# Set-up of a two-layer graph kernel rebuilt: how the weights' scales are found, who converts the weights, and when

## The chip, the cores and the metric

The kernel runs on one NeuronCore of a Trainium2 chip. The metric is the device time of one execution in microseconds (us). Lower is better.

## What is computed

128 graphs of 128 nodes with 384 features pass two attention layers, each behind a layer norm and a ReLU and each added to its input.

```python
h = jnp.maximum(_layernorm(x, axis=-1), 0.0)
x = x + _L0_gnn_ref(h, adj, W, b, w_src, w_dst, H_w, H_b)   # 12 heads of 32, gated
h = jnp.maximum(_layernorm(x, axis=-1), 0.0)
x = x + _L1_gnn_ref(h, Wq, bq, Wk, bk, Wv, bv, Wf, bf, adj)  # 6 heads of 64
```

The first layer projects h with W and takes its tanh. It forms scores from two vectors (w_src, w_dst), and masks and normalises them. It then averages the projected features (plus b, then ELU) and mixes the result with h by a gate sigmoid(h H_w' + H_b). The second layer is ordinary masked attention with Wq, Wk, Wv and an output projection Wf with biases. All six weights are 384x384.

## The kernel before

An item is one graph. A software pipeline of NB + 9 = 137 steps runs over 128 items. In step t each engine runs its own `body(t)`, a hand-ordered list of pieces for items t, t-1, ..., t-9: the first layer's norm of item t, its projection (PE `project`, L643 to L649, called at L704) and gate (L723), scores of item t-1, softmax of t-2 and t-3, the second layer of t-4 to t-8, the store of t-9. Engines meet through one semaphore per kind of piece (`after`), and through those of the DMAs (`loaded`). In the trace of the kernel before, the projection of item 0 is the first matmul of L645.

**Split weights.** Matmuls run in float16 with each operand split in a high and a low part: `whi` and `wlo` [128, 6, 3, 384]. Three products of the parts make one projection of 9 matmuls. For the parts to fit, each weight m is multiplied by a power of two, `scl[:, m]`, found from its largest absolute value. `inv` and `fac` undo the factors later. Column 8 (S_DS) of `scl` is for `w_ds`, the two score vectors on all partitions, and columns 6 and 7 (V0, V1) for the two values.

**Set-up before.** SyncE issues 14 loads (L198 to L203): the six weights, 576 KB each, into tiles of the pipeline that are not in use yet (`w32`), then b, w_dst, w_src on all partitions, then the other biases. The first block of adj (L209), a second one (L214) and the first x tiles (L217) follow. GpSimd fills constants (L262 to L283). VectorE takes the maximum of each weight per partition (L435 to L445) and spreads the bias bv (L447). GpSimd takes the maximum over partitions (L285). VectorE then forms scales in a chain of small instructions, each of which waits for the one ahead (`chain`, L450 to L472), and both parts of all six weights, 384x3 columns at a time (L473 to L475). TensorE multiplies bv with the unconverted Wf in float32 (L633 to L635), and VectorE adds the result to the bias of the output (L479). That instruction raises `weights_done`. GpSimd, ScalarE, TensorE and VectorE itself wait for it (L286, L337, L636, L480) before step 0.

**The first item's way.** Its order is: VectorE statistics (L490, L509, L522), GpSimd power (L292), VectorE `nmr` (L537), ScalarE ReLU (L371) and the cast to the high part (L390), GpSimd low part (L307), a transposing DMA on SyncE (L227), TensorE projection (L704), ScalarE tanh `th` (L362), VectorE `ths`, sums and the source and destination columns `sdn` (L551 to L600), TensorE transpose of those (L656), ScalarE copy `sdT` (L408), three small DMAs (L233), score matmuls (L711, L713), and ScalarE `lk` (L376, L378).

**Order on an engine.** ScalarE's last piece of step 1 that runs is the `sdT` copy. VectorE's is the last `sdn` column (L600). ScalarE runs the ReLU of item t behind the tanh of item t-1. Every engine takes its own list strictly in order.

## Time and profile before

| | us |
|---|---|
| median of 3 runs | 1921.86 (1921.81 to 1921.94) |
| the profiled execution, its own time | 1918.69 |
| its span in the trace | 1916.7 |
| TensorE busy (share of the span) | 1839.5 (96%) |
| ScalarE busy | 1776.0 (93%) |
| VectorE busy | 1708.4 (89%) |
| GpSimd busy | 1303.4 (68%) |
| first projection matmul starts | 48.83 |

The span counts from the first instruction of the trace. The execution's own time is 1.99 us longer. Numbers of L are lines of the kernel before. Engines: PE is TensorE's matmul, DVE VectorE, ACT ScalarE, POOL GpSimd, SPq SyncE's queue of DMA issues.

### The profile page before, as it was taken

Reading aid. Unit: us, or ns where it says so; the run is one execution under the profiler, and the core shown is the slowest. Engines: PE = TensorE matmul, PEld = TensorE weight load, DVE = VectorE, ACT = ScalarE, POOL = GpSimd, SP = SyncE. Lnnn points to the kernel's source line nnn. Section 1 sums busy time; section 2 is a strip of 40 time slices with the busy share of each in tenths; the row PEclk is TensorE's granted clock in tenths of the full one; section 3 lists DMA queues with packets and bytes.
Section 4 is the critical chain, followed back from the end, with each engine's and each line's share of the span. In section 5 each row is a group of like instructions: output and inputs, shape, how many; then the busy total and the mean of one; then the engine's idle time right before and its main releaser. Section 6 shows DMA issues by size and latency. Waiting matters only on the chain.

```text
span 1916.7 us, 54557 instructions
## 1 busy us (share of the span) xinstructions
PE 1839.5 (96%) x21126; PEld 1373.7 (72%) x21126; DVE 1708.4 (89%) x4013; ACT 1776.0 (93%) x4353; POOL 1303.4 (68%) x1567
## 2 busy tenths in 40 slices
PE   0689999999999999999999999999999999999998
PEld 0267777777777777777777777777777777777776
DVE  6699999999999999999999999999999999999984
ACT  0699999999999999999999999999999999999993
POOL 3467676776777776767767767767677677677662
PEclk7799999999999999999999999999999999999999
DMA  3366666766667666667666666676666766667753
GB/s 108 73 119 123 133 123 128 133 118 134 129 123 134 125 129 132 122 128 131 121 130 133 123 132 126 127 135 117 133 129 121 134 128 126 131 123 127 132 106 74
DMA packets 753889, 237.31 MB, mean 124 GB/s; under 512 B 717536, under 2 KB 752864, under 8 KB 753632
## 3 DMA queue, kind: packets, MB, share of 16 engines
q1 hardware_dynamic: 753632, 233.83, 64.1%
q8 instruction: 168, 2.75, 0.6%
q14 instruction: 89, 0.73, 0.1%
HBM read 31.61 MB, written 25.17 MB: 30 GB/s over the span
## 4 chain that ended last, share of the span: by engine, by line
PE 92%; DVE 3%; ACT 2%; DMA 2%; issue 1%; POOL 1%; SPq 0%; POOLq 0%; DVEq 0%; ACTq 0%
PE ps L645 14%; PE ps L648 13%; PE ps L646 13%; PE ps L682 9%; PE ps L698 6%; PE ps L711 4%; PE ps L750 4%; PE ps L667 3%; PE ps L664 3%; PE ps L661 3%; PE ps L740 3%; PE ps L743 3%; PE ps L737 3%; PE ps L695 2%; PE ps L713 2%; PE ps L640 2%
## 5 line engine op out<-in xcount | busy, mean ns | idle before, releaser
L300 POOL TENSOR_TENSOR eh<-fexp,hq 128x384 f32<-128x384 f32 x128 | 208.7, 1630 | 228.7 <-DVE fexp L546 228.7
L344 ACT ACTIVATE lk<-lk,mx 128x128 f32<-128x128 f32 x1024 | 312.2, 394 | 0.0
L645 PE MATMUL ps<-whi,h0T 128*128 128x384 f16 x768 | 253.9, 331 | 35.2 <-DMA h0T<-h0n 35.2
L646 PE MATMUL ps<-wlo,h0T 128*128 128x384 f16 x768 | 252.5, 329 | 0.0
L307 POOL TENSOR_TENSOR h0n<-h,h0n 128x384 f16<-128x384 f32 x128 | 117.3, 916 | 192.8 <-ACT h0n L390 192.8
L385 ACT ACTIVATE p<-ps,mx 128x128 f32<-128x128 f32 x768 | 211.8, 389 | 1.7 <-DVE mx L533 1.7
L494 DVE SCALAR_TENSOR_TENSOR qkT<-ps,inv,qkb 128x768 f32<-128x768 f32 x128 | 130.2, 1017 | 86.9 <-PE ps L667 86.9
L682 PE MATMUL ps<-vp,p1T 128*128 128x65 f32 x1536 | 196.1, 277 | 0.9 <-ACT p1T L412 0.9
L682 PEld LDWEIGHTS ps<-vp,p1T 128*128 128x128 f32 x1536 | 181.3, 192 | 1.3 <-ACT p1T L412 1.1
L400 ACT ACTIVATE lk<-lk,mx 128x128 f32<-128x128 f32 x512 | 169.2, 449 | 4.6 <-DVE mx L580 4.6
L648 PE MATMUL ps<-whi,h0T 128*128 128x384 f16 x768 | 169.0, 330 | 0.0
L542 DVE TENSOR_TENSOR p0n<-lk,p0n 128x1024 f16<-128x1024 f32 x128 | 155.7, 1216 | 1.4 <-ACT p0n L353 1.2
L610 DVE TENSOR_REDUCE mx<-lk 128x8 f32<-128x1024 f32 x128 | 154.1, 1204 | 0.0
L292 POOL TENSOR_TENSOR rstd<-ve,mhalf 128x1 f32<-128x1 f32 x128 | 70.2, 548 | 122.6 <-DVE ve L522 122.6
L327 POOL TENSOR_TENSOR p0m<-lk,p0m 128x512 f16<-128x512 f32 x128 | 148.8, 1163 | 0.0
L645 PEld LDWEIGHTS ps<-whi,h0T 128*128 128x128 f16 x768 | 75.4, 98 | 95.3 <-issue 32.0
L378 ACT ACTIVATE lk<-ps,inv 128x1024 f32<-128x1024 f32 x128 | 141.9, 1109 | 0.0
L353 ACT CAST p0n<-lk 128x1024 f16<-128x1024 f32 x128 | 134.0, 1047 | 0.1
L551 DVE TENSOR_TENSOR ths<-th,w_ds 128x768 f32<-128x768 f32 x128 | 122.2, 955 | 9.7 <-ACT th L362 9.7
L737 PE MATMUL ps<-h1T,whi 128*128 128x128 f16 x1152 | 127.0, 219 | 2.7 <-ACT lk L378 2.7
L645 PE MATMUL ps<-whi,cxT 128*128 128x384 f16 x384 | 124.9, 326 | 4.3 <-DMA cxT<-cxn 4.3
L325 POOL TENSOR_TENSOR xh<-xin,hq 128x384 f32<-128x384 f32 x128 | 128.5, 1004 | 0.0
(156 smaller groups left out, 6738.1 us busy)
## 6 DMA issues: line engine op xcount, KB each, us to landing
xin<-in_x SPq DMA_DIRECT2D x128, 192.0 KB, 2.9
out_x<-res SPq DMA_DIRECT2D x128, 192.0 KB, 2.3
rows_d<-sdT SPq DMA_DIRECT2D x384, 2.0 KB
adj<-in_adj SPq DMA_DIRECT2D x16, 128.0 KB, 2.3
h0T<-h0n SPq DMA_TRANSPOSE x128, 2.7
p0Tb<-p0m SPq DMA_TRANSPOSE x128, 3.3
p0Ta<-p0n SPq DMA_TRANSPOSE x128, 4.6
h1T<-h1n SPq DMA_TRANSPOSE x128, 2.9
```

The source lines that it names most:

```text
L300: nc.gpsimd.tensor_tensor(eh[:, g % 2, :], fexp[:, g % 2, :], hq[:, g % 4, :], ALU.subtract).then_inc(s["eh"], 1)
L327: nc.gpsimd.tensor_tensor(p0m[:, g % 2, 1], lk[:, g % 3, 2 * AB:A, :], p0m[:, g % 2, 0], ALU.subtract).then_inc(s["p0Tb_lo"], 1)
L344: last = nc.scalar.activation(lk[:, g % 3, h, :], lk[:, g % 3, h, :], ACT.Exp, bias=mx0[:, g % 2, h:h + 1])
L385: last = nc.scalar.activation(p1[:, g % 2, n, m, :], bank(B_S + n)[:, m, :], ACT.Exp, bias=mx1[:, g % 2, n, m:m + 1])
L400: last = nc.scalar.activation(lk[:, g % 3, h, :], lk[:, g % 3, h, :], ACT.Exp, bias=mx0[:, g % 2, h:h + 1])
L542: nc.vector.tensor_tensor(p0n[:, g % 2, 1], lk[:, g % 3, 0:2 * AB, :], p0n[:, g % 2, 0], ALU.subtract).then_inc(s["p0Ta_lo"], 1)
L610: nc.vector.tensor_reduce(mx0[:, g % 2, 0:2 * AB], lk[:, g % 3, 0:2 * AB, :], AX_X, ALU.max, negate=True).then_inc(s["mx0a"], 1)
L645: mm(dst, xT[:, 0, c, :], whi[:, w, c, :], start=(c == 0), stop=False)
L646: mm(dst, xT[:, 0, c, :], wlo[:, w, c, :], start=False, stop=False)
L648: last = mm(dst, xT[:, 1, c, :], whi[:, w, c, :], start=False, stop=(c == KC - 1))
L682: last = mm(ps[:, B_PV1, h * (DH + 1):(h + 1) * (DH + 1)], p1T[:, g % 2, h % 2, h // 2, :], vp[:, g % 3, h, :], start=True, stop=True)
L737: mm(ps[:, B_QK + 0, m * N:(m + 1) * N], whi[:, W_Q, k, m * P:(m + 1) * P], h1T[:, g % 2, 0, k, :], start=(k == 0), stop=False)
```

## The change

- Loads are issued in another order: b, W, w_dst, w_src, and then the other five weights and the biases.
- GpSimd makes the float32 identity `ident` first, and small constant tiles (`floors`, `tops`, `itops`, `ones`), ten memsets more in all, with two more waits of its own. Its all-partition maximum and its wait for the weights go. It waits for the bias (`bias_done`) in step 3.
- VectorE takes b's maximum first, then the six weights', then that of `w_ds`, and five small instructions make `wall`. TensorE turns `wall` into 9 rows. VectorE reduces each to one number, cuts it to a power of two and lays it on a diagonal. TensorE multiplies a tile of ones with that, which spreads the nine numbers to all partitions, and VectorE makes `scl` and `inv` by one reciprocal and two products. This part, `scales()`, stands behind VectorE's step 0.
- The high parts are made by ScalarE, 384 columns at a time, and the low parts by VectorE behind it: W_H and W_G (six high and six low parts), and `w_ds` by one instruction of ScalarE, between steps 0 and 1, and the other four weights, 12 high and 12 low, between steps 1 and 2. ScalarE has 3 + 1 + 3 instructions ahead of its step 1 and 12 ahead of its step 2, and VectorE 6 behind its step 0 and 12 behind its step 1.
- The float32 product of bv and Wf moves ahead of TensorE's step 1, and the sum with the output bias to the end of VectorE's step 1.
- TensorE waits for W_H's low part ahead of step 0, for W_G's ahead of step 1 and for all ahead of step 4; ScalarE for all ahead of step 4.

```diff
-            for m in (ident, identb, identh, rows_d, sdn):
+            nc.gpsimd.memset(ident[:], 0.0).then_inc(consts_set, 1)
...
-            pool.wait_ge(maxima_done, 1)
-            nc.gpsimd.partition_all_reduce(wall[:], wmax[:], P, RMAX).then_inc(maxima_spread, 1)
-            pool.wait_ge(weights_done, 1)
+                if t == 3:
+                    pool.wait_ge(bias_done, 1)
...
-            act.wait_ge(weights_done, 1)
+            def weight(m, c):
+                nc.scalar.mul(whi[:, m, c, :], w32(m)[:, c, :], scl[:, m:m + 1]).then_inc(whi_done, 1)
...
+                if t == 1:
+                    act.wait_ge(scales_set, 1)
+                    for c in range(KC):
+                        weight(W_H, c)
+                    nc.scalar.mul(w_ds[:].rearrange("p k n -> p (k n)"), w_ds[:].rearrange("p k n -> p (k n)"),
+                                  scl[:, S_DS:S_DS + 1]).then_inc(w_ds_scaled, 1)
+                    for c in range(KC):
+                        weight(W_G, c)
+                if t == 2:
+                    for m in (W_Q, W_K, W_V, W_F):
+                        for c in range(KC):
+                            weight(m, c)
+                if t == 4:
+                    act.wait_ge(wlo_done, 6 * KC)
                 body(t)
...
+            def scales():
+                nonlocal count
+                dve.wait_ge(maxima_turned, 1)
+                chain(nc.vector.tensor_reduce(wcol[:], turned, AX_X, ALU.max))
+                chain(ts(wcol[:].bitcast(I32), wcol[:].bitcast(I32), 0x7F800000, None, ALU.bitwise_and))
+                ts(wdiag[:], ident[0:9, 0:9], wcol[:], None, ALU.mult).then_inc(scale_diag, 1)
+                dve.wait_ge(scale_spread, 1)
+                nc.vector.reciprocal(scl[:], spread)
+                chain(tt(inv[:], spread, itops[:], ALU.mult))
+                tt(scl[:], scl[:], tops[:], ALU.mult).then_inc(scales_set, 1)
...
+            def weight(m, k):
+                for c in range(KC):
+                    dve.wait_ge(whi_done, KC * k + c + 1)
+                    stt(wlo[:, m, c, :], w32(m)[:, c, :], scl[:, m:m + 1], whi[:, m, c, :], ALU.mult,
+                        ALU.subtract).then_inc(wlo_done, 1)
...
+                if t == 0:
+                    scales()
+                    weight(W_H, 0)
+                    weight(W_G, 1)
+                    dve.wait_ge(w_ds_scaled, 1)
+                    dve.wait_ge(w_loaded[9], 16)
+                    nc.vector.tensor_copy(bvb, bvc[:].unsqueeze(2).to_broadcast([P, KC, P])).then_inc(bv_spread, 1)
...
+                if t == 1:
+                    for k, m in enumerate((W_Q, W_K, W_V, W_F)):
+                        weight(m, k + 2)
+                    dve.wait_ge(w_loaded[10], 16)
+                    dve.wait_ge(bv_mm, 1)
+                    stt(bfr[:], bfr[:], -1.0, ps[:, 2, 0:D], ALU.add, ALU.add).then_inc(bias_done, 1)
...
+            pe.wait_ge(maxima_done, 1)
+            nc.tensor.transpose(turned, wall[:], ident[:]).then_inc(maxima_turned, 1)
+            pe.wait_ge(scale_diag, 1)
+            mm(spread, ones[:], wdiag[:], start=True, stop=True).then_inc(scale_spread, 1)
             for t in range(STEPS):
+                if t == 0:
+                    pe.wait_ge(wlo_done, KC)
+                if t == 1:
+                    pe.wait_ge(setup_pool, 24)
+                    pe.wait_ge(wlo_done, 2 * KC)
+                    pe.wait_ge(bv_spread, 1)
+                    for c in range(KC):
+                        last = mm(ps[:, 2, 0:D], bvb[:, c, :], w32(W_F)[:, c, :], start=(c == 0), stop=(c == KC - 1))
+                    last.then_inc(bv_mm, 1)
+                if t == 4:
+                    pe.wait_ge(wlo_done, 6 * KC)
                 body(t)
```

## Rows read from the trace of the kernel before

**Rows 1.** The page, part 1: busy time, share of the span and instructions.

```profile
PE 1839.5 (96%) x21126; PEld 1373.7 (72%) x21126; DVE 1708.4 (89%) x4013; ACT 1776.0 (93%) x4353; POOL 1303.4 (68%) x1567
```

**Rows 2.** Busy time of a middle stretch; then waits, 140 to 1850 us (total, times, longest).

```profile
400.00:800.00 400.00, 400.00 (x4657) 301.03 (x4654) 365.93 (x869) 389.12 (x956) 283.80 (x339) 1.00 0.67 127
...
ACT th L362 <- PE ps L648: 44.1, 119, 0.4
```

**Rows 3.** Timeline of set-up: start us, length us, engine, line, operation, count [idle before].

```profile
12.49 1.35 DVE L437 TENSOR_REDUCE wmax<-qkT 128x1 f32<-128x1152 f32 x1
...
15.29 0.95 DVE L444 TENSOR_REDUCE wmax<-w_ds 128x1 f32<-128x768 f32 x1 [0.80 <-DMA w_ds<-in_w_src]
...
20.61 0.42 POOL L285 PARTITION_ALL_REDUCE wall<-wmax  x1 [5.79 <-issue]
...
25.80 0.82 DVE L474 TENSOR_SCALAR whi<-lk,scl 128x1152 f16<-128x1152 f32 x1
26.65 1.42 DVE L475 SCALAR_TENSOR_TENSOR wlo<-lk,scl,whi 128x1152 f16<-128x1152 f32 x1
...
39.64 0.55 DVE L479 SCALAR_TENSOR_TENSOR bfr<-bfr,ps 128x384 f32<-128x384 f32 x1
```

**Rows 4.** Issue of the first two x loads (timeline); landing of the first (DMA view).

```profile
10.68 2.49 SPq L217 DMA_DIRECT2D xin<-in_x  x2
...
xin<-in_x SPq DMA_DIRECT2D x1, 192.0 KB, 7.7
```

**Rows 5.** Timeline, from step 0 to the first projection.

```profile
40.23 0.56 DVE L490 BATCH_NORM_STATS2 bst<-xin 128x6 f32<-128x384 f32 x1
...
41.35 0.60 POOL L292 TENSOR_TENSOR rstd<-ve,mhalf 128x1 f32<-128x1 f32 x1 [20.32 <-DVE ve L522]
...
42.28 1.28 ACT L371 ACT_TABLE_LOAD   x1 [42.28 <-DVE nmr L537]
...
48.83 0.48 PE L645 MATMUL ps<-whi,h0T 128*128 128x384 f16 x1 [27.84 <-DMA h0T<-h0n]
```

**Rows 6.** Timeline of steps 1 and 2.

```profile
51.90 0.58 ACT L362 ACTIVATE th<-ps,inv 128x384 f32<-128x384 f32 x1 [7.07 <-PE ps L648]
...
53.11 0.51 ACT L390 CAST h0n<-h 128x384 f16<-128x384 f32 x1
...
55.66 0.17 DVE L600 TENSOR_TENSOR sdn<-sd,sdn 128x12 f16<-128x12 f32 x1
...
56.28 0.27 ACT L408 COPY sdT<-ps 120x128 f16<-120x128 f16 x1 [2.66 <-PE ps L656]
...
57.38 0.21 DVE L537 TENSOR_SCALAR nmr<-mv,rstd 128x1 f32<-128x1 f32 x1 [0.67 <-POOL rstd L292]
57.43 0.50 PE L645 MATMUL ps<-whi,h0T 128*128 128x384 f16 x1 [1.19 <-DMA h0T<-h0n]
...
61.14 0.96 DVE L551 TENSOR_TENSOR ths<-th,w_ds 128x768 f32<-128x768 f32 x1 [3.55 <-ACT th L362]
...
62.36 0.69 ACT L376 ACTIVATE lk<-ps,inv 128x512 f32<-128x512 f32 x1 [0.66 <-PE ps L713]
```

**Rows 7.** ScalarE's timeline in step 6: two neighbours of 384 columns.

```profile
95.33 0.60 ACT L358 ACTIVATE fexp<-feat,neg 128x384 f32<-128x384 f32 x1
95.83 0.56 ACT L362 ACTIVATE th<-ps,inv 128x384 f32<-128x384 f32 x1
```

**Rows 8.** The bias product; TensorE by stretch: us, PE busy (x), granted clock, DMA share, GB/s.

```profile
16.81 4.18 PE L634 MATMUL ps<-qkT,gb 128*128 128x384 f32 x6 [16.81 <-DVE gb L447]
...
20.00:21.00 1.00, 0.98 (x2) 1.00 0.00 0
...
25.00:26.00 1.00, 0.00 (x0) 0.53 0.00 0
...
52.00:53.00 1.00, 0.00 (x0) 0.81 0.00 0
...
62.00:63.00 1.00, 1.00 (x7) 0.70 0.00 0
```

More of the change, by code:

```diff
@@ L59, in program @@
         wall = sb("wall", [P, 9])
+        floors = sb("floors", [P, 9])
+        tops = sb("tops", [P, 9])
+        itops = sb("itops", [P, 9])
+        ones = sb("ones", [9, P])
+        wcol = sb("wcol", [9, 1])
+        wdiag = sb("wdiag", [9, 9])
         scl = sb("scl", [P, 9])
@@ L143, in program @@
         src_ones = sdn[:, :, 0:96].rearrange("p i (r m) -> p i r m", m=32)[:, :, :, 2 * A:2 * A + 2]
+        turned = ps[0:9, 3, 0:P]
+        spread = ps[:, 3, P:P + 9]
         def w32(m):
@@ L196, in on_rows @@
                 return v.rearrange("(o n) -> o n", o=1).to_broadcast([rows, v.shape[0]])
-            for n, (dst, src) in enumerate([
-                    (w32(W_H), W), (w32(W_G), HwT), (w32(W_Q), Wq), (w32(W_K), Wk), (w32(W_V), Wv), (w32(W_F), Wf),
-                    (b0r[:], on_rows(b, P)), (w_ds[:, 0, :], on_rows(w_dst, P)), (w_ds[:, 1, :], on_rows(w_src, P)),
-                    (bvc[:], bv), (bfr[:], on_rows(bf, P)), (hbr[:], on_rows(H_b, P)),
-                    (qkb[:, 0, :], bq), (qkb[:, 1, :], bk)]):
+            for n, dst, src in (
+                    (6, b0r[:], on_rows(b, P)), (W_H, w32(W_H), W), (7, w_ds[:, 0, :], on_rows(w_dst, P)),
+                    (8, w_ds[:, 1, :], on_rows(w_src, P)), (W_G, w32(W_G), HwT), (W_Q, w32(W_Q), Wq), (W_K, w32(W_K), Wk),
+                    (W_V, w32(W_V), Wv), (W_F, w32(W_F), Wf), (9, bvc[:], bv), (10, bfr[:], on_rows(bf, P)),
+                    (11, hbr[:], on_rows(H_b, P)), (12, qkb[:, 0, :], bq), (13, qkb[:, 1, :], bk)):
                 sp.dma_start(dst, src).then_inc(w_loaded[n], 16)
@@ L270, in _ @@
             nc.gpsimd.memset(vp[:], 1.0).then_inc(setup_pool, 1)
[L271 to L273 removed]
+            pool.wait_ge(setup_pool, 10)
+            count = 10
+            for m in (identb, identh):
                 nc.gpsimd.affine_select(out=m[:], in_=m[:], compare_op=ALU.not_equal, fill=1.0, base=0,
@@ L446, in _ @@
-            dve.wait_ge(w_loaded[9], 16)
-            nc.vector.tensor_copy(bvb, bvc[:].unsqueeze(2).to_broadcast([P, KC, P])).then_inc(bv_spread, 1)
-            dve.wait_ge(maxima_spread, 1)
-            for dst, src in ((V0, W_H), (V1, W_V), (W_Q, W_K)):
-                chain(tt(wall[:, dst:dst + 1], wall[:, dst:dst + 1], wall[:, src:src + 1], ALU.max))
-            chain(nc.vector.tensor_copy(wall[:, W_K:W_K + 1], wall[:, W_Q:W_Q + 1]))
-            chain(ts(wall[:], wall[:], 1e-30, None, ALU.max))
@@ L467, in _ @@
-            chain(ts(b0r[:], b0r[:], scl[:, V0:V0 + 1], None, ALU.mult))
-            chain(ts(w_ds[:].rearrange("p k n -> p (k n)"), w_ds[:].rearrange("p k n -> p (k n)"), scl[:, S_DS:S_DS + 1],
-                     None, ALU.mult))
-            dve.wait_ge(w_loaded[12], 16)
-            dve.wait_ge(w_loaded[13], 16)
-            chain(ts(qkb[:, 0, :], qkb[:, 0, :], SCALE, None, ALU.mult))
-            for m in range(6):
-                chain(ts(whi[:, m], w32(m), scl[:, m:m + 1], None, ALU.mult))
-                chain(stt(wlo[:, m], w32(m), scl[:, m:m + 1], whi[:, m], ALU.mult, ALU.subtract))
@@ L476, in _ @@
-            dve.wait_ge(w_loaded[10], 16)
-            dve.wait_ge(w_loaded[11], 16)
-            dve.wait_ge(bv_mm, 1)
-            stt(bfr[:], bfr[:], -1.0, ps[:, 0, 0:D], ALU.add, ALU.add).then_inc(weights_done, 1)
-            dve.wait_ge(weights_done, 1)
+            chain(nc.vector.tensor_reduce(wmax[:, S_DS:S_DS + 1], w_ds[:].rearrange("p k n -> p (k n)"), AX_X, ALU.max,
+                                          apply_absolute_value=True))
+            dve.wait_ge(consts_set, 12)
+            tt(wmax[:, V0:V1 + 1], wmax[:, V0:V1 + 1], wmax[:, W_H:W_V + 1:W_V - W_H], ALU.max)
@@ L625, in _ @@
                 body(t)
+                if t == 0:
[5 more added lines that the diff above has]
+                    nc.vector.tensor_copy(bvb, bvc[:].unsqueeze(2).to_broadcast([P, KC, P])).then_inc(bv_spread, 1)
+                    dve.wait_ge(w_loaded[12], 16)
+                    dve.wait_ge(w_loaded[13], 16)
+                    chain(ts(qkb[:, 0, :], qkb[:, 0, :], SCALE, None, ALU.mult))
+                    dve.wait_ge(w_loaded[11], 16)
+                if t == 1:
[4 more added lines that the diff above has]
+                    stt(bfr[:], bfr[:], -1.0, ps[:, 2, 0:D], ALU.add, ALU.add).then_inc(bias_done, 1)
+                    dve.wait_ge(bias_done, 1)
         @block.tensor
@@ L629, in _ @@
             mm = nc.tensor.matmul
-            pe.wait_ge(setup_pool, 26)
-            pe.wait_ge(bv_spread, 1)
-            pe.wait_ge(w_loaded[W_F], 16)
-            for c in range(KC):
-                last = mm(ps[:, 0, 0:D], bvb[:, c, :], w32(W_F)[:, c, :], start=(c == 0), stop=(c == KC - 1))
-            last.then_inc(bv_mm, 1)
-            pe.wait_ge(weights_done, 1)
             def values_of(dst, pT, v):
```

60 lines of the change are left out of this document (34 added, 26 removed).

## The prediction, made before the changed kernel ran

> **What bounds the kernel now.** I read the shares first: TensorE is busy 96% of the span [rows 1]. The stretches then say where. From 400 to 800 us TensorE is busy for all 400.00 us at a granted clock of 1.00, with ScalarE behind it at 389.12 [rows 2]. So the middle of the kernel is TensorE's own work, no engine makes it wait, and the change leaves every instruction of it alone. What the change can move is the front: TensorE's first projection starts at 48.83 us [rows 5]. I therefore followed the timeline of the front. Each item's start is a chain of latencies over five engines, and nothing in it catches up, so I expect a shift of the front to reach the end of the kernel one for one.
>
> In the front the reader should see one chain: loads land until 15.3, maxima until 16.2, GpSimd's maximum ends at 21.0, VectorE's small scale instructions fill the time to 25.8, twelve conversions of 0.82 and 1.42 us run to 39.6, the bias ends at 40.2 [rows 3], and only then does item 0's norm begin at 40.23 [rows 5]. From there to the projection it is another 8.60 us (48.83 - 40.23).
>
> **Part one, up to item 0's norm.** In the new order VectorE runs maxima, then step 0, then the scales. The last maxima depend on the loads. Before, the six weights were reduced by 13.84 and w_src landed at 15.3 [rows 3]. The same bytes now come with w_src ahead and Wf last, so I put Wf's landing at 14.9 (between 14.3 and 15.3, since the bytes are the same and only the order differs). Behind it stand one reduction of 1.35, one of 0.95 and five small ones, about 0.2 each from start to start: 14.9 + 1.35 + 0.95 + 1.0 = 18.2. Item 0's norm also needs its x tile, issued at 10.68 and landed 7.7 later, at 18.4 [rows 4]. Both are due at once, and I take 18.5. All that stood between 16.2 and 40.2 on the way to the norm is gone from it: the gain there is 40.23 - 18.5 = 21.7. If a load is late by a microsecond, so is everything.
>
> GpSimd has some ten small memsets and two waits more, and must be ready for its power instruction at 18.5 + (41.35 - 40.23) = 19.6. Its fills end at 14.8 before, since the wait in front of its maximum began there (20.61 - 5.79) [rows 3]. At 0.1 to 0.2 each the new ones end by 17, so they cost nothing. Had GpSimd less than this cover, they would cost up to 2.
>
> **Part two, to the first projection.** The norm, the table load, the ReLU, the split and the transposing DMA keep their 8.60 us [rows 5]: projection at 18.5 + 8.6 = 27.1. Is W_H ready? The ScalarE operand `nmr` is there at 2.05 behind the norm's start (42.28 - 40.23), so at 20.55. The scales follow: three small VectorE instructions (0.6), one tiny matmul between VectorE and a reader (0.45, as from the end of L600 to the start of L408 [rows 6]), three more (0.6), so 22.2. ScalarE is free only at 23.1: table load 1.28 [rows 5], ReLU 0.63 (from the tanh's end at 52.48 to the cast at 53.11), cast 0.51 [rows 6] and a hand-over. Three high parts at 0.50 give 24.6, the last low part 25.2. That is 1.9 us ahead of 27.1, so the new scale chain and W_H's parts cost nothing. `w_ds` (about 0.9) and W_G (1.5) then hold ScalarE to 27.0, before the tanh at 30.2. VectorE ends W_G's low part at 27.5, the spread of bv and qkb at 28.3 and item 1's `nmr` at 30.1, against a need at 30.7. This cover is thin (0.6).
>
> The lead at the first projection is 48.83 - 27.1 = **21.7 us**. It ends at 27.1 + 3.05 = 30.15 (before: 51.9 [rows 6]).
>
> **Part three, the bias product.** It now stands between projection 0 and the transpose of the score columns. Those columns are due 55.83 - 51.90 = 3.93 behind the projection, at 34.1 [rows 6]. In the trace before, six matmuls took 4.18 us at a granted clock of 1.00, the 2.4 GHz level [rows 8]. Now TensorE has been idle and the level decides. The clock was 0.5 when projection 0 ran and rose inside 52 to 53, 3.5 us behind its first matmul; after projection 1 began at 57.43 it rose inside 62 to 63, 5.2 behind [rows 6, 8]. By these two rises the clock is full at 30.6 to 32.3. The product then starts at 30.15 and ends at 34.2 to 35.1. I take 34.3: only 0.2 is lost, since VectorE's columns hide the rest. Were the columns there at once, all 4.2 would show.
>
> The trace had the product at full clock although TensorE had done nothing for 16.8 us [rows 8]. The Trainium skill, on the page "TensorE: Matmul & The Clock Gate", section "Part 1: The HAM clock gate", says that the throttled state is the default and that activity releases it. This row speaks against that for the start of a program, but the low clock after 25 us agrees with it. By the page alone the product would be wholly at the low level, which is the first rival below.
>
> **Part four, the other four weights.** They stand behind ScalarE's `sdT` copy, which ends 0.7 behind (55.83 to 56.55 before [rows 6]), at 35.0. Twelve high parts follow. No row has ScalarE scale 384 columns from memory to float16 by a per-partition factor. The nearest is the 384-column Exp with one such operand: 0.60 long, 0.50 to its neighbour [rows 7]. The bounds are the cast with none, 0.51 long and so 0.41 from start to start [rows 6], and 0.61 with no overlap. I take 0.50: 12 x 0.50 = 6.0 (4.9 to 7.3), to 41.0. VectorE follows with low parts of 0.47 (a third of 1.42) to 0.55 [rows 3] and ends at 41.6. The output bias, 0.5, ends at 42.1, then item 2's norm to `nmr` takes 1.85 (from L600's end at 55.83 to 57.59 is 1.76 [rows 6], and 0.1 for the wait on the bias): 43.95. Only then come ScalarE's ReLU of item 2 and VectorE's `ths` of item 1, at 44.0. Before, `ths` was at 61.14, after an idle 3.55 us [rows 6]. So that idle time hides part: from projection 0's end it was 9.3 us, now it is 13.85, **4.6 us given back**. Projection 1 at 35.7, its scores and the first gate run beside it, so the wait for them at 62.36 [rows 6] is gone, but VectorE is late and takes that. Late next is VectorE with `ths`, sums and maxima, which it did without a pause before.
>
> SyncE's queue issues the same loads and transposes in both, with no new wait, at no cost. The waits at step 4 and GpSimd's at step 3 are met by 42.1 us, when step 2 has hardly begun, so they cost nothing.
>
> **The sum.** 21.7 - 4.6 = 17.1 us. On the profiled execution: 1918.69 - 17.1 = 1901.6, span 1899.6. The median of the runs lies 3.17 above that execution. On it: 1921.86 - 17.1 = **1904.8**.
>
> **Rivals.**
> - **The product stays at the low clock.** For: the clock was low from 25 us on, and PE's work between is one projection. Against: both rises above. Six matmuls of 1.28 end at 37.9 instead of 34.3, and everything behind the copy moves by 3.6: 1908.4.
> - **The fill runs at the low clock more often.** Projection 2 now follows an idle stretch of some 10 us (40.5 to 50.5) in which the clock can fall, as it did by 26 us after stopping at 21 [rows 8]. Nine matmuls at 0.32 instead of 0.16 are 1.4, and three such steps 4.3: 1909.1. Against: the scores there also wait for small DMAs, and later projections had a low clock already.
> - **Slower.** The middle repeats 120 times with ScalarE busy 97% of it. If engines settle with another offset, TensorE could wait in each round for ScalarE as long as ScalarE now waits for it in front of `th`: 44.1/119 = 0.37 [rows 2]. 120 x 0.37 = 44 gives 1949. It decides from 17.1/120 = 0.14 us a round. Against: the order of every list is the same, and TensorE's rounds leave no gap in any stretch read.
> - **No difference.** The middle would have to swallow the lead, with another engine ending last. ScalarE's 389 in 400 speaks against it.
>
> **How the numbers follow.** My sum has 0.66, the low-clock product 0.14, the low-clock fill 0.14, the slower case 0.03, no difference 0.03. The sum's own bounds are -1.1 and +1.3 for the conversions, +0.8 for the clock's rise, and -0.6 to +1.5 for the loads. With the two milder rivals the range is 1901 to 1910.5. About 0.2% (3.8 us) can be told from no change. Only the last two cases leave less than that: faster 0.94, same 0.03, slower 0.03.
>
> **What would show it.** The first projection at 27.1, behind the transposing DMA and not behind `wlo`. The bias product's matmuls 0.64 apart from the second on. Twelve conversions 0.50 apart from 35.0. `ths` of item 1 at 44.0. TensorE busy 400 of 400 in the middle. The forecast is wrong if the first x tile or Wf lands later than 18.4 and 15.3, if the conversions are 0.6 apart, or if rounds of the middle are longer.

## The result, and the profile after

| us | before | changed |
|---|---|---|
| median of 6 runs each | 1921.26 (1919.33 to 1921.94) | 1902.94 (1901.18 to 1903.44) |
| the profiled execution, its own time | 1918.69 | 1901.18 |
| its span | 1916.7 | 1898.9 |

The ratio is 0.9904, with a 95% interval of 0.9893 to 0.9915: faster by 18.3 us. The forecast was 1904.8, and the range held the result. From here on numbers of L are lines of the changed kernel, or of the kernel whose rows are shown.

The shares come first, as before. Busy time of the changed kernel, from its page:

```profile
PE 1839.2 (97%) x21129; PEld 1374.6 (72%) x21129; DVE 1704.8 (90%) x4013; ACT 1787.4 (94%) x4372; POOL 1306.0 (69%) x1576
```

Against [rows 1], TensorE's busy time is the same to 0.3 us, ScalarE's is 11.4 more (it took over the high parts), and VectorE's is 3.6 less. So the 18 us didn't come out of any engine's work. The middle says the same. Here is the stretch from 400 to 800 us (columns as in [rows 2]: span, then PE, PEld, DVE, ACT, POOL busy with counts, granted clock, DMA share, GB/s), and the wait ahead of the tanh from 120 to 1830 us:

```profile
400.00:800.00 400.00, 400.00 (x4630) 300.49 (x4629) 366.70 (x872) 389.37 (x955) 284.18 (x338) 1.00 0.64 128
...
ACT th L389 <- PE ps L691: 44.1, 119, 0.4
```

TensorE is busy for all 400.00 us, and the 119 waits in front of `th` still add up to 44.1, as in [rows 2]. That reading stood, to the decimal, and with it fell the slower rival, which needed 0.14 us a round.

The gain must then be in the front. Timeline of the changed kernel, the table load and then from the last instruction of the maxima to the first projection (start us, length us, engine, line, operation, count, [idle before <- what ended it]):

```profile
0.72 1.28 ACT L398 ACT_TABLE_LOAD   x1 [0.72 <-PEq L838]
...
17.27 0.15 DVE L492 TENSOR_TENSOR wall<-wmax,floors 128x2 f32<-128x2 f32 x1
...
18.18 0.56 DVE L523 BATCH_NORM_STATS2 bst<-xin 128x6 f32<-128x384 f32 x1 [0.76 <-DMA xin<-in_x]
...
19.30 0.56 POOL L318 TENSOR_TENSOR rstd<-ve,mhalf 128x1 f32<-128x1 f32 x1 [3.97 <-DVE ve L555]
19.89 0.21 DVE L570 TENSOR_SCALAR nmr<-mv,rstd 128x1 f32<-128x1 f32 x1 [0.74 <-POOL rstd L318]
20.14 0.71 ACT L398 ACTIVATE h<-xin,nmr,rstd 128x384 f32<-128x384 f32 x1 [18.14 <-DVE nmr L570]
...
21.46 0.91 POOL L333 TENSOR_TENSOR h0n<-h,h0n 128x384 f16<-128x384 f32 x1 [1.61 <-ACT h0n L417]
21.68 0.72 DVE L503 TENSOR_TENSOR scl<-scl,tops 128x9 f32<-128x9 f32 x1
...
22.43 1.62 ACT L364 ACTIVATE whi<-lk,scl 128x384 f16<-128x384 f32 x3 [1.05 <-DVE scl L503]
23.16 1.68 DVE L512 SCALAR_TENSOR_TENSOR wlo<-lk,scl,whi 128x384 f16<-128x384 f32 x3
25.38 0.48 PE L688 MATMUL ps<-whi,h0T 128*128 128x384 f16 x1 [4.02 <-DMA h0T<-h0n]
```

The norm begins at 18.18 instead of 40.23 [rows 5], and VectorE stood ready 0.76 us for the x tile. The projection starts at 25.38 instead of 48.83, and what released it is the transposing DMA, not the weight: W_H's last low part ended at 24.84 (23.16 + 1.68). The lead there is 23.5 us. The same view from projection 0's end to item 1's `ths`, and item 3's `nmr`:

```profile
28.21 3.25 PE L808 MATMUL ps<-qkT,gb 128*128 128x384 f32 x6
28.45 0.58 ACT L389 ACTIVATE th<-ps,inv 128x384 f32<-128x384 f32 x1 [2.05 <-PE ps L691]
...
32.27 0.17 DVE L633 TENSOR_TENSOR sdn<-sd,sdn 128x12 f16<-128x12 f32 x1
32.49 0.27 PE L699 MATMUL ps<-identh,sdn 128*120 128x128 f16 x1 [1.03 <-DVE sdn L633]
32.80 0.27 ACT L435 COPY sdT<-ps 120x128 f16<-120x128 f16 x1 [1.98 <-PE ps L699]
32.96 1.62 ACT L364 ACTIVATE whi<-lk,scl 128x384 f16<-128x384 f32 x3
33.61 1.68 DVE L512 SCALAR_TENSOR_TENSOR wlo<-lk,scl,whi 128x384 f16<-128x384 f32 x3 [1.17 <-ACT whi L364]
...
38.38 1.67 DVE L512 SCALAR_TENSOR_TENSOR wlo<-qkT,scl,whi 128x384 f16<-128x384 f32 x3
39.04 0.57 ACT L389 ACTIVATE th<-ps,inv 128x384 f32<-128x384 f32 x1
39.97 0.55 DVE L675 SCALAR_TENSOR_TENSOR bfr<-bfr,ps 128x384 f32<-128x384 f32 x1
40.55 0.56 DVE L523 BATCH_NORM_STATS2 bst<-xin 128x6 f32<-128x384 f32 x1
42.18 0.21 DVE L570 TENSOR_SCALAR nmr<-mv,rstd 128x1 f32<-128x1 f32 x1 [0.67 <-POOL rstd L318]
42.31 0.95 DVE L584 TENSOR_TENSOR ths<-th,w_ds 128x768 f32<-128x768 f32 x1
...
51.92 0.21 DVE L570 TENSOR_SCALAR nmr<-mv,rstd 128x1 f32<-128x1 f32 x1 [2.83 <-POOL rstd L318]
```

Two things are to be seen. TensorE stands idle 1.03 us between the bias product and the transpose of the score columns, so the product is on nobody's way. And VectorE, once its first low part has waited 1.17 us for ScalarE's first high part, works without a gap through the low parts and the bias into item 2's norm, where it waits 0.67 us for GpSimd. All that time `th` of item 1, out at 39.61, waits for `ths`, which starts at 42.31. From projection 0's end (28.42) that is 13.9 us, against 9.3 before: 4.6 us of the 23.5 are given back here.

What becomes of the lead afterwards can be followed by one instruction per item, the start of `ths`:

| start of `ths`, us | item 1 | item 2 | item 5 | item 13 | span |
|---|---|---|---|---|---|
| before | 61.1 | 71.4 | 109.5 | 221.5 | 1916.7 |
| changed | 42.3 | 53.2 | 91.1 | 203.4 | 1898.9 |
| lead | 18.8 | 18.2 | 18.4 | 18.1 | 17.8 |

18.8 us at item 1 are 17.8 at the end. The shift goes through 120 rounds nearly whole.

### The profile page after: what moved, and what is told of

Same layout as the page of the kernel before. It is cut to its first block, busy times and chain, and to the rows that moved or that the text cites. A ratio compares the mean times of both kernels' runs of the same rounds, so it can differ in the third digit from the quotient of the medians.

```text
span 1898.9 us, 54590 instructions
## 1 busy us (share of the span) xinstructions
PE 1839.2 (97%) x21129; PEld 1374.6 (72%) x21129; DVE 1704.8 (90%) x4013; ACT 1787.4 (94%) x4372; POOL 1306.0 (69%) x1576
## 4 chain that ended last, share of the span: by engine, by line
PE 93%; DVE 3%; DMA 1%; ACT 1%; issue 1%; POOL 0%; SPq 0%; POOLq 0%; DVEq 0%
PE ps L688 14%; PE ps L691 13%; PE ps L689 13%; PE ps L725 9%; PE ps L741 6%; PE ps L793 4%; PE ps L754 4%; PE ps L707 3%; PE ps L710 3%; PE ps L704 3%; PE ps L786 3%; PE ps L783 3%; PE ps L780 3%; PE ps L738 2%; PE ps L756 2%; PE ps L683 2%
## 5 line engine op out<-in xcount | busy, mean ns | idle before, releaser
L329 POOL TENSOR_TENSOR x1b<-x,bfr 128x384 f32<-128x384 f32 x128 | 127.9, 999 | 0.0
L346 POOL TENSOR_TENSOR cxn<-cx,cxn 128x384 f16<-128x384 f32 x128 | 117.7, 920 | 14.5 <-ACT cxn L394 14.5
```

## The experiments

All kernels start from the changed one, except the two that say otherwise. The kernel before ran beside each set, with medians from 1920.51 to 1920.97. Where a median is said to be so much more or less than the changed kernel's, it is held against the 1902.18 of experiment 1. Leads below are starts of `ths` against the profiled execution of before.

**1. The changed kernel once more.** No edit. It gives the base on the chip of the first set.

> The changed kernel itself, as the base for the other runs of this call. Both theories: ratio to the kernel before 0.990 to 0.991, first projection matmul at 25.4 us, ths of item 1 at 42.3.

Measured 1902.18 (1900.27 to 1902.95), ratio 0.9897 [0.9882, 0.9912]. The first projection is at 25.20 and `ths` of item 1 at 42.11, so the front repeats within 0.2 us. Item 13 is at 204.2 against 203.4: two executions of one kernel can differ by 0.8 in the fill.

**2. GpSimd's maximum in place of TensorE's.**

```diff
+            pool.wait_ge(maxima_done, 1)
+            nc.gpsimd.partition_all_reduce(wcol[:], wall[:], P, RMAX).then_inc(maxima_turned, 1)
...
-                chain(nc.vector.tensor_reduce(wcol[:], turned, AX_X, ALU.max))
...
-            nc.tensor.transpose(turned, wall[:], ident[:]).then_inc(maxima_turned, 1)
-            mm(spread, ones[:], wdiag[:], start=True, stop=True).then_inc(scale_spread, 1)
```

> The spread of the maxima goes back to GpSimd, ahead of its power instruction of item 0; all else as changed. Theory (the maximum lies on the chain to item 0's norm): GpSimd starts at 17.45 and takes 4.7 as before, so its power instruction moves from 19.3 to 22.2 and the first projection from 25.4 to 28.3; median 2.9 us above the changed kernel. Rival (x's landing and the conversions hide the maximum): below 1 us.

Measured 1911.94 (1911.28 to 1912.28), ratio 0.995 [0.9937, 0.9962]: 9.8 us over the changed kernel, where I expected 2.9. Timeline of this kernel:

```profile
21.36 0.42 POOL L313 PARTITION_ALL_REDUCE wcol<-wall  x1 [5.82 <-issue]
...
28.57 0.59 POOL L321 TENSOR_TENSOR rstd<-ve,mhalf 128x1 f32<-128x1 f32 x1 [6.79 <-issue]
29.20 0.21 DVE L570 TENSOR_SCALAR nmr<-mv,rstd 128x1 f32<-128x1 f32 x1 [9.75 <-POOL rstd L321]
...
34.71 0.48 PE L688 MATMUL ps<-whi,h0T 128*128 128x384 f16 x1 [34.71 <-DMA h0T<-h0n]
```

The instruction is 0.42 long. GpSimd is idle 5.82 us ahead of it, and then 6.79 us **behind** it, ended by nothing but its own issue, before its next ordinary instruction. VectorE waited 9.75 us for that one. The first projection is 9.3 later than in the changed kernel (34.71 - 25.38), and `ths` of item 1 also 9.3 (51.6). In the kernel before GpSimd had nothing to do from the end of its maximum at 21.03 until 41.35 [rows 3, 5], so a second pause there would show in no row. With the maximum left on GpSimd the change would have been worth 9.0 us (1920.91 - 1911.94), and without it 18.7.

The Trainium skill, on the page "GPSIMD Engine Reference", section "2.1 Instruction dispatch", says that the first call to a freshly loaded kernel of that engine pays about 6 us, with no instruction in the profile. The pause ahead agrees in size (5.79 [rows 3], and 5.82 here), though not closely: the figure of the Trainium skill leaves waiting for an event out, and 1.4 us of the 5.79 and 2.1 of the 5.82 had passed before the maxima were there (at 16.24 and at 17.64). The second pause is shown by the row at 28.57 alone.

**3. The other four weights ahead of step 1 instead of step 2.**

```diff
-                if t == 2:
                     for m in (W_Q, W_K, W_V, W_F):
                         for c in range(KC):
                             weight(m, c)
...
+                    for k, m in enumerate((W_Q, W_K, W_V, W_F)):
+                        weight(m, k + 2)
...
-                    for k, m in enumerate((W_Q, W_K, W_V, W_F)):
-                        weight(m, k + 2)
```

ScalarE's part falls into what it does ahead of step 1, and VectorE's moves from the end of its step 1 to the end of its step 0.

> The other four weights are converted ahead of step 1, with W_G, not ahead of step 2. Theory (it is the idle time they stand in that counts, and both places have about 4 us of it): item 1's nmr moves from 29.3 to about 35.5, the give-back in step 2 disappears, and ths of item 1 comes at 44.4 for 42.3: 2 us slower than the changed kernel. Rival (work in front of step 1 is free, as step 1 waits for TensorE anyway): not slower, or up to 4 us faster. Second rival (step two hides nearly all and step one nothing): 6 us slower.

Measured 1904.53 (1902.96 to 1904.95), ratio 0.991 [0.9897, 0.9924]: 2.35 more than the changed kernel (expected 2). Timeline of this kernel:

```profile
45.02 0.96 DVE L583 TENSOR_TENSOR ths<-th,w_ds 128x768 f32<-128x768 f32 x1 [3.54 <-ACT th L389]
```

`ths` of item 1 is at 45.02 (expected 44.4), 2.7 behind the changed kernel, and now with VectorE idle 3.54 in front of it. So moving the twelve conversions to step one only adds: nothing of step two's loss comes back, for VectorE now waits where it worked before, and it works where item 1 needed it.

**4. VectorE alone makes both parts of the four weights.**

```diff
-                    for k, m in enumerate((W_Q, W_K, W_V, W_F)):
-                        weight(m, k + 2)
+                    for m in (W_Q, W_K, W_V, W_F):
+                        chain(ts(whi[:, m], w32(m), scl[:, m:m + 1], None, ALU.mult))
+                        stt(wlo[:, m], w32(m), scl[:, m:m + 1], whi[:, m], ALU.mult, ALU.subtract).then_inc(wlo_done, 1)
```

> The four weights of step two by VectorE alone, both parts, whole weights of 1152 columns as in the kernel before; ScalarE makes none of them. Theory (VectorE is last in that stretch): 4 x 2.27 = 9.1 us from 32.5, so 41.6 for 40.05, and ths of item 1 1.5 us later; median 1.5 above the changed kernel. Rival (ScalarE's 12 parts are what delays step 2): faster by up to 2.5 us.

Measured 1903.91 (1902.09 to 1905.25), ratio 0.9908 [0.9894, 0.9921]: 1.7 more (expected 1.5), with `ths` of item 1 at 43.98, also 1.7 later. The bias sum behind the last low part starts at 41.64, against 39.97. That ScalarE shares the four weights is worth about 1.7 us: the two sets of runs overlap, but the rows give the same number.

**5. The old order of the loads.**

```diff
-                    (6, b0r[:], on_rows(b, P)), (W_H, w32(W_H), W), (7, ...), (8, ...), (W_G, ...), (W_Q, ...), (W_K, ...),
-                    (W_V, ...), (W_F, w32(W_F), Wf), (9, bvc[:], bv), (10, bfr[:], on_rows(bf, P)),
+                    (W_H, w32(W_H), W), (W_G, ...), (W_Q, ...), (W_K, ...), (W_V, ...), (W_F, ...),
+                    (6, b0r[:], on_rows(b, P)), (7, ...), (8, ...), (9, bvc[:], bv), (10, bfr[:], on_rows(bf, P)),
```

> The loads go back to their old order (W to Wf, then b, w_dst, w_src) and VectorE takes b's maximum after the six weights; all else as changed. Theory (the order of the loads is worth nothing, as the norm waits for x anyway): maxima end at 16.9 to 17.4, item 0's norm starts when x lands, at 18.0 to 18.5, and the median stays within 0.5 us of the changed kernel's. Rival (w_ds last costs its reduction behind the landing): 1 to 2 us slower.

Measured 1903.27 (1903.11 to 1903.63), ratio 0.9909 [0.9894, 0.9924]: 1.1 more. By itself this is no larger than the spread of the changed kernel's runs (1900.27 to 1902.95), but the rows show it too. It lies in the rival's range, and for another reason than the rival's. The maxima end at 15.4, two us earlier than with the new order, but the x tile comes later. Timeline of this kernel:

```profile
19.38 0.56 DVE L523 BATCH_NORM_STATS2 bst<-xin 128x6 f32<-128x384 f32 x1 [3.94 <-DMA xin<-in_x]
...
26.59 0.48 PE L688 MATMUL ps<-whi,h0T 128*128 128x384 f16 x1 [4.02 <-DMA h0T<-h0n]
```

VectorE waits 3.94 for the tile, and the norm begins 1.2 later than in the changed kernel (19.38 - 18.18). The projection follows by the same 1.2. Once the scales stand behind step 0, the first load that matters is x.

**6. The bias product three times over.** The product is computed 3 times into the same place, so only its length changes.

```diff
-                    for c in range(KC):
+                    for c in [c for _ in range(3) for c in range(KC)]:
```

> The float32 product of bv and Wf is computed three times over, 18 matmuls for 6 (the same result). It shows the clock and the cover. Theory A (TensorE is at 1.2 GHz when the product starts, although the record says 1.00, and rises some 5 us behind the first projection matmul): the first matmuls of the product stand 0.64 us apart, the later ones 0.32; 18 of them take about 7.2 us, end at 35.4, and ths of item 1 moves by 3.0. Theory B (the record is right, 0.64 is the pace at 2.4 GHz): all 18 stand 0.64 apart, 11.5 us, and ths of item 1 moves by 7.3.

Measured 1902.06 (1901.45 to 1904.66), ratio 0.9906 [0.9889, 0.9922]. Timeline of this kernel, weight loads of the product apart, then TensorE alone by stretch (PE busy, granted clock, DMA share, GB/s):

```profile
28.50 6.97 PE L808 MATMUL ps<-qkT,gb 128*128 128x384 f32 x18
...
29.14 0.33 PEld L808 LDWEIGHTS ps<-qkT,gb 128*128 128x128 f32 x1 [0.31 <-issue]
...
30.42 4.43 PEld L808 LDWEIGHTS ps<-qkT,gb 128*128 128x128 f32 x14 [0.31 <-issue]
```

```profile
28.00:29.00 1.00, 1.00 (x4) 1.00 0.00 0
...
31.00:32.00 1.00, 1.00 (x4) 1.00 0.00 0
```

The first loads are 0.64 apart, and the fourteen from 30.42 on are 0.32 apart (4.43 / 14). The pace doubled at about 30.4, while the record of the granted clock reads 1.00 on both sides of it. So before its first recorded change this record tells nothing: by their pace the matmuls ran at 1.2 GHz, then at 2.4. `ths` of item 1 came 3.0 later, as expected, but the median did not: the lead against the changed kernel's 18.1 at item 13 is 17.0, and 16.9 at the end. By item 5 the kernel was 1.1 us behind the one execution of the changed kernel and 0.4 behind the other, so the fill had taken back 1.7 or 2.6 us. A part can be seen at item 3: from the issue of its transposing DMA to its first matmul it took 2.8 us here (58.86 to 61.64) and 4.4 in the changed kernel (57.00 to 61.42), so that the projection was only 0.2 later. Why that DMA was quicker isn't shown.

**7. Item 2's norm ahead of the low parts.** On VectorE the low parts of Wq, Wk and Wv go behind item 2's `nmr`. Wf's go into step 3 together with the bias, and its high parts into ScalarE's step 2. GpSimd waits for the bias in step 6 instead of 3. The work is the same.

```diff
+                if t == 2:
+                    for k, m in enumerate((W_Q, W_K, W_V)):
+                        weight(m, k + 2)
...
+                if t == 3:
+                    weight(W_F, 5)
+                    stt(bfr[:], bfr[:], -1.0, ps[:, 2, 0:D], ALU.add, ALU.add).then_inc(bias_done, 1)
...
-                if t == 1:
-                    for k, m in enumerate((W_Q, W_K, W_V, W_F)):
-                        weight(m, k + 2)
```

> The low parts of Wq, Wk and Wv stand behind item 2's norm on VectorE, not ahead of it; Wf's parts and the sum with the output bias move into idle time of steps 2 and 3. Theory (the 4.6 us given back in step 2 is VectorE's norm queued behind the low parts, plus Wf's share): ths of item 1 at 39.2 for 42.3 and the ReLU of item 2 at 38.3 for 42.4, median 3 us below the changed kernel. Rival (the given-back time is ScalarE's or comes back in step 3): within 1 us of the changed kernel.

Measured 1898.84 (1897.25 to 1899.3), ratio 0.9884 [0.9869, 0.9899]: 3.3 less than the changed kernel. Timeline of this kernel:

```profile
34.19 0.21 DVE L578 TENSOR_SCALAR nmr<-mv,rstd 128x1 f32<-128x1 f32 x1 [0.67 <-POOL rstd L318]
34.32 1.67 DVE L515 SCALAR_TENSOR_TENSOR wlo<-lk,scl,whi 128x384 f16<-128x384 f32 x3
...
39.08 0.95 DVE L595 TENSOR_TENSOR ths<-th,w_ds 128x768 f32<-128x768 f32 x1
```

`ths` of item 1 was expected at 39.2 and came at 39.08, 3.2 ahead of 42.31. From the last score column it is 6.4 us (32.65 to 39.08) in place of 9.9 (32.44 to 42.31), and the rows say where the 3.4 come from. Wf's three low parts and the bias sum, 2.2 us (38.38 to 40.55), now stand in step 3, where VectorE of the changed kernel had idle time (2.83 us at 51.92). The other 1.2 are the wait ahead of the first low part: the norm runs in that time. So much of the 4.6 us was given back by the place where the work stood, not by its amount. The edit moves both things at once, and no run has one of them alone.

**8. The kernel before without ScalarE's wait for the weights.** One run, from the kernel before.

```diff
-            act.wait_ge(weights_done, 1)
```

> The kernel before with one line less: ScalarE does not wait for weights_done ahead of step 0 (its first instruction waits for nmr in any case). Theory (the table load was 1.28 us on the way because it stood behind that wait): the load runs at about 0.7 us, the ReLU of item 0 starts at 42.3 instead of 43.58 and the first projection at 47.55 instead of 48.83. Rival (the load stays in front of the ReLU): no change.

Measured 1919.72 in one run. Timeline of this kernel:

```profile
0.72 1.28 ACT L370 ACT_TABLE_LOAD   x1 [0.72 <-PEq L779]
...
21.81 0.42 POOL L285 PARTITION_ALL_REDUCE wall<-wmax  x1 [6.95 <-issue]
...
43.44 0.71 ACT L370 ACTIVATE h<-xin,nmr,rstd 128x384 f32<-128x384 f32 x1 [41.44 <-DVE nmr L536]
```

With no wait ahead of it the table load runs at 0.72, as it does in the changed kernel. From the norm (41.43) to the projection (48.70) it is 7.27 instead of 8.60: 1.3 us off the way. The projection itself was no earlier, for in this execution GpSimd's maximum started 1.2 later than in [rows 3], behind a pause of 6.95 in place of 5.79. That pause isn't one fixed number.

**9. The first x tile as fifth load.** x[0] is loaded right behind w_src, ahead of the other five weights, and item 0's statistics stand between the maxima.

```diff
-                    (8, w_ds[:, 1, :], on_rows(w_src, P)), (W_G, w32(W_G), HwT), ...
+                    (8, w_ds[:, 1, :], on_rows(w_src, P)), (None, xin[:, 0, :], x[0]), (W_G, w32(W_G), HwT), ...
```

> The first x tile is loaded ahead of the second weight, item 0's statistics run among the maxima and nmr behind the last of them; all else as changed. Theory (x's landing at 18.2 and the maxima at 17.4 are two bounds of equal length, and the norm's chain behind them is what a second start could hide): scl is ready at 19.4, the first projection starts at 21.6 for 25.4, released by the low parts of W_H and no longer by the transpose, and the median is 3 to 4 us below the changed kernel. Rival (GpSimd's fills hold its power instruction to 15.9 and the chain behind takes as long): first projection at 24 or later, less than 1.5 us gained.

Measured 1899.9 (1899.04 to 1900.65), ratio 0.9892 [0.9876, 0.9908]: 2.3 less than the changed kernel (expected 3 to 4). Timeline of this kernel:

```profile
22.81 0.50 PE L703 MATMUL ps<-whi,h0T 128*128 128x384 f16 x1 [2.98 <-DVE wlo L526]
```

The projection was expected at 21.6. It now waits for the weight's low part, not for the transposing DMA: the weight chain has become the late one, and `scl` was ready only at 20.32. One small instruction of that chain took long beside GpSimd's low part of h:

```profile
18.25 0.91 POOL L333 TENSOR_TENSOR h0n<-h,h0n 128x384 f16<-128x384 f32 x1 [2.29 <-ACT h0n L417]
18.33 0.86 DVE L513 TENSOR_SCALAR wdiag<-ident,wcol 9x9 f32<-9x9 f32 x1
```

In the changed kernel the same instruction was 0.22 long, with GpSimd idle.

**10. Experiments 7 and 9 together**, with the spread of bv and the scaling of qkb moved into `scales()`, where VectorE waits for TensorE.

```diff
                 ts(wdiag[:], ident[0:9, 0:9], wcol[:], None, ALU.mult).then_inc(scale_diag, 1)
+                dve.wait_ge(w_loaded[9], 16)
+                nc.vector.tensor_copy(bvb, bvc[:].unsqueeze(2).to_broadcast([P, KC, P])).then_inc(bv_spread, 1)
...
+                ts(qkb[:, 0, :], qkb[:, 0, :], SCALE, None, ALU.mult).then_inc(setup_dve, 1)
...
                 dve.wait_ge(scale_spread, 1)
```

> x first and norm first together, and the spread of bv and the scaling of the bias bq moved into VectorE's wait for the second small matmul. Theory (the two gains add up, as they lie behind each other on one chain): first projection at 21.6, ths of item 1 at 35.3, median 6.5 to 7.5 us below the changed kernel, about 1895.5. Rival (a gain in the front is taken back in the fill): less than 5 us.

Measured 1894.58 (1894.43 to 1895.28), ratio 0.9865 [0.9849, 0.9881]: 7.6 less than the changed kernel (expected 6.5 to 7.5). `ths` of item 1 starts at 36.11 (expected 35.3). It beats both kernels, and the two gains add up: 3.3 + 2.3 would be 5.6. The other 2.0 may be the moved small work and what differs from run to run; no run takes them apart.

**11. The same, with TensorE kept busy in the fill.** 48 idle matmuls of 384 columns in steps 2 to 4, whose result nobody reads.

```diff
+            def keep_busy(t):
+                if 2 <= t <= 4:
+                    for _ in range(8):
+                        mm(ps[:, 3, 0:D], whi[:, W_H, 0, 0:P], whi[:, W_H, 0, :], start=True, stop=True)
```

> r3_both with 48 float16 matmuls of 384 columns more, whose result nobody reads, in TensorE's idle time of steps 2 to 4 (8 ahead of the score columns and 8 ahead of the projection in each). Theory (the three-times product gave back 2.6 of its 3.0 us in steps 2 to 5 because it kept the clock high): granted clock above 0.9 from 40 to 70 us, matmuls of the projections of items 2 to 4 0.16 apart and not 0.32, 2 to 3 us below r3_both at ths of item 5. Rival (that recovery was not the clock's): no gain, or a loss of up to 1 us where the added matmuls are in the way.

Measured 1892.62 (1892.54 to 1893.08), ratio 0.9855 [0.9837, 0.9872]: the fastest of all. The stretch from 40 to 50 us, TensorE alone, of experiment 10 and then of this one:

```profile
40.00:50.00 10.00, 5.95 (x25) 0.83 0.41 90
```

```profile
40.00:50.00 10.00, 7.22 (x41) 1.00 0.35 77
```

The clock did stay at the 2.4 GHz level from 40 to 60 us (from 60 to 70 it was 0.83, against 0.66 in experiment 10), but the theory was about the fill, and the fill gained nothing: item 5's `ths` is at 84.6, against 84.2 in experiment 10. The 2 us appear only at the other end, from the last `ths` to the end of the span: 71.0 us against 73.2. The last projection of the kernel, timeline of experiment 10 and then of this one:

```profile
1886.46 0.50 PE L708 MATMUL ps<-whi,cxT 128*128 128x384 f16 x1 [3.77 <-DMA cxT<-cxn]
```

```profile
1885.95 0.34 PE L708 MATMUL ps<-whi,cxT 128*128 128x384 f16 x1 [3.76 <-DMA cxT<-cxn]
```

After the same idle time TensorE is at a granted clock of 0.50 in experiment 10, with matmuls 0.32 apart, and at 1.00 in this one, with 0.16. From there to the end it is 6.04 us against 4.65, which is 1.4 of the 2.2. The other 0.8 lie some 25 us ahead of the end, where TensorE waited 0.65 for a transposing DMA in experiment 10 and not here. So the 2 us are found, but whether idle matmuls at 50 us have anything to do with them is open. Other kernels of this study vary there too (72.5 in the changed kernel, 75.0 in experiment 7).

**12. The kernel before, with TensorE's spread of the maxima alone.** Everything else of the change is left out.

```diff
-            pool.wait_ge(maxima_done, 1)
-            nc.gpsimd.partition_all_reduce(wall[:], wmax[:], P, RMAX).then_inc(maxima_spread, 1)
...
+            nc.tensor.transpose(turned, wmax[:], ident[:]).then_inc(maxima_turned, 1)
+            mm(spread, ones[:], wdiag[:], start=True, stop=True).then_inc(maxima_spread, 1)
```

> The kernel before with one part of the change alone: TensorE spreads the maxima (transpose, maximum on 9 partitions, diagonal, product with ones, copy out) in place of GpSimd's maximum; every other line as before. Theory (GpSimd's maximum costs 4.4 to 4.8 us ahead of itself, and the 6.8 us behind it were hidden by the conversions in the kernel before): VectorE's scale chain starts about 3 us earlier, at 18 us, the first projection at 45.7 for 48.83, the median 3 us below the kernel before; so the spread is worth 3 us there and 9.8 in the changed kernel. Rival (the time behind the maximum was on the way before too): about 9 us below.

Measured 1914.23 (1912.16 to 1916.99), ratio 0.9965 [0.9953, 0.9977]: 6.7 less than before, between the 3 and the 9 of the two theories. Timeline of this kernel:

```profile
17.11 0.17 DVE L460 COPY wall<-ps 128x9 f32<-128x9 f32 x1 [0.68 <-PE ps L646]
...
44.80 0.48 PE L661 MATMUL ps<-whi,h0T 128*128 128x384 f16 x1 [23.60 <-DMA h0T<-h0n]
```

The nine numbers are spread at 17.3, against 21.0 [rows 3]. The first projection is 4.0 earlier than in the profiled execution of before, and the lead is still 4.1 at item 13. The profiled executions were not typical ones: that of before was 2.3 us below the 1920.97 of this set, and this one 0.8 above its own median. They are 3.7 apart (1918.69 - 1915.04), and 2.3 + 3.7 + 0.8 are the medians' 6.7, but for rounding. The pause ahead of GpSimd's maximum was 5.79 in that execution and 6.95 in experiment 8, so before may usually pay more for its maximum than the execution shown. One execution can't settle it.

The leads side by side, as starts of `ths` earlier than in before:

| kernel | item 1 | item 5 | item 13 | end of span |
|---|---|---|---|---|
| changed | 18.8 | 18.4 | 18.1 | 17.8 |
| 1 changed, again | 19.0 | 17.6 | 17.4 | 16.5 |
| 2 GpSimd's maximum | 9.6 | 8.1 | 7.8 | 6.5 |
| 3 step one | 16.1 | 15.8 | 15.5 | 14.1 |
| 4 VectorE alone | 17.2 | 16.2 | 16.0 | 14.9 |
| 5 old load order | 17.6 | 17.1 | 17.1 | 15.9 |
| 6 product three times | 16.1 | 17.2 | 17.0 | 16.9 |
| 7 norm first | 22.1 | 22.9 | 22.9 | 20.1 |
| 8 before, without the wait | 0.1 | 0.1 | -0.2 | -1.0 |
| 9 x first | 20.9 | 20.3 | 20.3 | 20.0 |
| 10 both | 25.0 | 25.3 | 25.2 | 24.2 |
| 11 both, TensorE kept busy | 25.1 | 24.9 | 24.9 | 26.1 |
| 12 spread alone | 4.2 | 4.4 | 4.1 | 3.5 |

The order at item 1 is nearly the order at the end. Between item 1 and item 13 the lead moves by up to 1.8, and in the last stretch by up to 2.8.

## Why the prediction was right, and where its steps were off

The mechanism was the one forecast: the front moves, part of the move is lost in step two, and the rest reaches the end. In its steps, us:

| step | forecast | measured |
|---|---|---|
| scales' input ready (maxima end) | 18.2 | 17.4 |
| item 0's norm begins | 18.5 | 18.18 |
| `scl` ready | 22.2 | 22.40 |
| W_H's low part ends | 25.2 | 24.84 |
| first projection | 27.1 | 25.38 |
| bias product ends | 34.3 | 31.46 |
| the twelve high parts, each | 0.50 | 0.507 |
| the last low part ends | 41.6 | 40.05 |
| `ths` of item 1 | 44.0 | 42.31 |
| given back between projection 0 and `ths` | 4.6 | 4.6 |
| lead at `ths` of item 1 | 17.1 | 18.8 |

**The first item's way: 1.4 us too long.** "The norm, the table load, the ReLU, the split and the transposing DMA keep their 8.60 us" is the term that was mis-sized. It took 7.20 (25.38 - 18.18). The table load, 1.28 of them in [rows 5], was on that way only because `weights_done` stood ahead of it. With that wait gone it ran at 0.72. Experiment 8 shows it by itself, at 1.3 us. The edit was in the diff, and I had counted the row as part of the chain without asking what held it there. The other 0.3 is the x tile. Together they are the 1.7 by which `ths` of item 1 came early. The gain was 18.3 us where I had 17.1, so 1.2 of them reached the result; the lead itself fell from 18.8 at item 1 to 17.8 at the end. The rest of the distance between 1904.8 and 1902.94 is the base: the median of before was 1921.86 in the runs shown, and 1921.26 with those of the result.

**The cover of W_H was thinner than I said.** I gave it 1.9 us; it had 0.5. Without the table load ScalarE came earlier and waited 1.05 for `scl`. And `scl`'s last product took 0.72. The cover of item 1's `nmr`, 0.6 in the forecast, was gone: ScalarE waited 0.53 for it, at no cost that the rows show, as VectorE was late in step two anyway. Experiment 9 went past this cover, and the weight took over at once.

**The conversions** were costed at 0.50 from a neighbour of another kind, and are 0.507 apart (from 32.96 to 39.04). The Trainium skill, on the page "ScalarE: Activation LUTs", section "What ACT_TABLE_LOAD costs", gives 186 ns + 0.833 ns an element, 93 ns for each pointer operand, and 93 ns of overlap between neighbours. Worked out for 384 columns and one operand that is an estimate of 0.506, and the trace agrees.

**The give-back** was right in size and in cause. Experiments 3, 4 and 7 bound it from three sides: with the conversions earlier `ths` of item 1 comes 2.7 later, with one engine 1.7 later, and with the norm first and Wf's share moved on 3.2 earlier.

**The bias product was right for a wrong reason.** I read the 4.18 us of [rows 8] as six matmuls at 2.4 GHz, because the record said 1.00, and priced the rival at 1.28 each. Experiment 6 shows 0.64 to be the pace at 1.2 GHz and 0.32 that at 2.4. The product can't be longer than it was, and that rival, at 0.14, could not have happened as priced. In the changed kernel the pace changed at about 30.4, 5.0 us behind the first matmul of projection 0 and close to the 30.6 to 32.3 of the forecast, and the six took 3.25: the first ones at the low level, as in that rival, and the last at the high one. The rule of the Trainium skill, on the page "TensorE: Matmul & The Clock Gate", section "Part 1: The HAM clock gate", that the throttled state is the default, I had set aside on the strength of that same record. The pace of the matmuls is on the rule's side.

**The low clock in the fill** was real, in part. The first matmuls of projection 2, timeline of the kernel before and then of the changed one:

```profile
68.28 0.34 PE L645 MATMUL ps<-whi,h0T 128*128 128x384 f16 x1 [3.34 <-DMA h0T<-h0n]
68.45 0.33 PE L646 MATMUL ps<-wlo,h0T 128*128 128x384 f16 x1
```

```profile
48.95 0.50 PE L688 MATMUL ps<-whi,h0T 128*128 128x384 f16 x1 [2.02 <-DMA h0T<-h0n]
...
49.56 0.53 PE L688 MATMUL ps<-whi,h0T 128*128 128x384 f16 x1
49.88 0.53 PE L689 MATMUL ps<-wlo,h0T 128*128 128x384 f16 x1
```

They are 0.32 apart instead of 0.16. The lead went from 19.3 at its start (68.28 - 48.95) to 18.2 at the `lk` of the same step (72.11 - 53.87). It is one step, not the three of that rival (projections 3 and 4 run 0.32 apart in both kernels, and 5 at 0.16 in both), and it stands where the lead at `ths` falls from 18.8 to 18.2. Experiment 11 took the low clock away from 40 to 60 us and gained nothing by item 5, so even this loss is not a safe price.

**"Nothing catches up in the fill"** was too strong. Experiment 6 lost 3 us at item 1, and 1.7 or 2.6 of them came back by item 5, by which execution of the changed kernel it is held against.

## What to carry to other kernels

Price a custom instruction of GpSimd by the idle time on both sides of it, and look for the second pause where the next ordinary instruction is close. When work is spread over steps, ask of each engine which piece of the next item stands behind it, and where that engine waits: nine low parts behind one norm, and the other three with the bias sum in a step with idle time, gave 3.3 us for no work saved. And where a wait is removed, look again at each row behind it that was only held there, such as a table load.
